# Gate attention of an RGCN with (node, query) pairs on the partitions, in place of features

## Chip, cores and metric

One Trainium2 chip, one core. The metric is the device time of one execution of the whole program in microseconds (us). What is measured is the whole four-layer network; the change touches its first layer's graph part alone.

## What is computed

The network adds eight blocks to x (256 nodes x 768 features). The first is two rounds of a relational graph convolution, each followed by a gate that lets every node attend to the 64 queries of its group. The 256 nodes form B = 8 groups of 32.

```python
def _gate(h, q, Wg, bg, Wq, bq):              # h: 256 x 768, q: 8 x 64 x 768
    h3 = h.reshape(B, N, F)                   # B = 8, N = 32, F = 768
    hg = einsum('bnf,gf->bng', h3, Wg[:, :F])
    qg = einsum('blf,gf->blg', q, Wg[:, F:]) + bg
    attn = sigmoid(hg[:, :, None, :] + qg[:, None, :, :])
    qi = einsum('bnlf,blf->bnf', attn, q)     # sum over the 64 queries l
    alpha = sigmoid(einsum('bnf,gf->bng', h3, Wq[:, :F]) + einsum('bnf,gf->bng', qi, Wq[:, F:]) + bq)
    return alpha * tanh(qi) + (1.0 - alpha) * h3
...
h = relu(_rgcn(x, ...)); h = _gate(h, query_embs, Wg, bg, Wq, bq)
h = relu(_rgcn(h, ...)); h = _gate(h, query_embs, Wg, bg, Wq, bq)
```

attn has 8 x 32 x 64 x 768 = 12.6 million elements in each gate, 98,304 on each of 128 partitions.

## The kernel before

The program is written out by hand for five engines: one function per stage and engine (`..._sync`, `..._pe`, `..._act`, `..._vec`, `..._pool`), each engine works through its own list in order, and semaphores with named points carry every dependency. Nothing is planned at run time. All DMAs are issued by SyncE in one order.

**Matmuls.** A weight of 128 x 768 (a "tile") lands in `raw`, ScalarE copies it to `WH` in fp32r (`feed_act`, L277), and VectorE (`feed_vec`, L286) or GpSimd (`feed_pool`, L293) writes the rest into `WL`. A product is then three fp32r matmuls of 256 or 512 columns per k-tile (`three_T`, `three_N`, through `mm`, L344). Four tiles of WH and WL are held; a unit of three tiles is one DMA of 1152 KB, and six units are held (`load_units`, L300). A plain fp32 matmul, such as the one with `ident`, shows in the trace as two matmul records.

**First stage** (`adj_*`, L567 to L677): counts of edges become adjacency matrices on TensorE; then `gates` (L585, L612) computes qg transposed, 6 x (128 features x 512 queries), and ScalarE adds bg. It stays in SBUF as `qgT`.

**Gate** (`gate_*`, L786 to L950), called twice. Features lie on the partitions, and hT, hgT, qiT are 6 x (128 x 256 nodes). `gate_h` makes hgT with 108 matmuls of 256 columns. Then 48 blocks of 32 nodes x 64 queries (6 feature tiles x 8 groups, 2048 columns each) go through five steps:

1. `gate_add` (L934): hg, broadcast over queries, plus qg, broadcast over nodes, into one of four buffers TB; 40 blocks by GpSimd, every sixth by VectorE (`GADD`).
2. ScalarE takes the sigmoid in two halves of 1024 columns into PSUM (`attend`, L833).
3. VectorE multiplies each half, from PSUM, by the queries back into TB (`attend`, L880).
4. TensorE adds eight slices of the block with `ident` as the weight, so that 64 queries become 8 (8 fp32 matmuls of 256 columns).
5. VectorE reduces those 8 (`finish`, L891).

After the 48 blocks, h and qi are split into two fp32r parts, and TensorE makes the 216 matmuls of the two halves of Wq into three banks (`products`, L808). Sigmoid, tanh and three VectorE operations per pair of tiles give the new h. `rgcn_*` of the second layer (L696, L735, L765), or `l0ffn_*` after the second gate, follows.

Of the kernel before, what the change touches and what calls it, by code (L numbers as in the profile page):

```python
# [5 lines left out]
P = 128  # L6
# [10 lines left out]
D = 768  # L17
# [15 lines left out]
def _cols():  # L33
    at = 0
    for name, n in [
        ("g0b1", 6), ("g0b2", 6), ("g0bg", 6), ("g0bq", 6),
# [6 lines left out]
        ("ident", 128), ("iota", 768), ("pidx", 2), ("lt8", 64), ("eps", 1),  # L43
    ]:
# [108 lines left out]
def build(nc, dr, out):  # L153
    ctx = ExitStack()
    with ctx:
# [9 lines left out]
        WH, WL = sb("WH", NPAIR * TILE, FR), sb("WL", NPAIR * TILE, FR)  # L165
        rowbuf = [sb(f"r{i}", 1024) for i in range(NROW)]
# [5 lines left out]
        NM = sb("NM", 512)  # L172
        C1 = sb("C1", 512)
# [4 lines left out]
        with nc.sbuf_tensor("pad", [P, 8192], F32), nc.sbuf_tensor("AS", [P, 3072], FR) as AS, \  # L178
                nc.sbuf_tensor("XS", [P, 3072], FR) as XS, nc.sbuf_tensor("GS", [P, 3072], FR) as GS:
            pass  # L180
# [13 lines left out]
        sems = [pe, act, vec, pool, hi, lo, log, *landed, *rowin, x_in, cols_in, edges_in, query_in, lora_in, stored]  # L194
# [119 lines left out]
        ROWS = ["f0bv", "f0bom", "f0bf2", "g1as1", "g1ad1", "g1b1", "g1as2", "g1ad2", "g1br2", "g1be2", "g1b2", "g1g2",  # L314
# [246 lines left out]
        qgT = wk(3072, k=6, n=512)  # L561
        qh, ql = (v[:, :].rearrange("p (k n) -> p k n", k=6) for v in (AS, XS))
        Cr = wk(6144, r=3, m=2, n=256)
# [3 lines left out]
        def adj_sync():  # L567
# [5 lines left out]
            load_units(FIRST["f0q"])  # L573

        def adj_pe():
# [9 lines left out]
            def gates(f0, f1):  # L585
# [14 lines left out]
            gates(4, 6)  # L600

        def adj_act():
            A.wait_ge(query_in, "queries")
            feed_act(gq + NPAIR - 1)
            for k in range(6):
                act_upper(qh[:, k, :], qT[:, k, :], "q", k)
            A.wait_ge(pe, "onehot", NEDGE_T - 1)
# [4 lines left out]
            def gates(f0, f1):  # L612
                act_gemm(gq, f1, lambda f: A.e.activation(
                    qgT[:, f, :], ps("qg", f), ACT.Identity, bias=col("g0bg", f, 1)).then_inc(*act("qg", f)), f0)

            gates(0, 4)
# [5 lines left out]
            gates(4, 6)  # L622

        def adj_vec():
# [14 lines left out]
            for j in (1, 3, 5):  # L639
                vec_copy(Cr[:, j // 2, j % 2, :], ps("acc", j)[:, 0:256], "Cr", j)  # L640
            vec_ln("ln0", x3, xn3, D, lambda m: V.wait_ge(x_in, "x"))
# [1994 lines left out]
```

## Time and profile before

| | us |
|---|---|
| median of 3 runs | 1686.85 (1683.33 to 1693.76) |
| profiled execution | 1687.04 |
| its span, first to last instruction | 1685.1 |
| outside the span | 1.9 |
| mean granted TensorE clock | 0.942 |
| TensorE busy | 1512.8 (90%) |
| VectorE busy | 1142.4 (68%) |
| ScalarE busy | 778.6 (46%) |
| GpSimd busy | 443.9 (26%) |
| bytes moved | 166 MB, 99 GB/s |

The two gates take about 222 us each, from about 137 and 432 us of the span. Times are from one profiled execution. A busy time of TensorE sums modelled spans of pipelined matmuls; where the number of matmuls and the time from start to start are known, the pace is read from those.

### The profile page before, as it was taken

The numbers are of one execution on the slowest core, as the hardware profiler recorded it, in microseconds if no ns is written. First come the engines' busy times: TensorE is split into PE (matmuls) and PEld (weight loads), VectorE is DVE, ScalarE is ACT, GpSimd is POOL, SyncE is SP. The second block draws the span as 40 slices with busy tenths as digits, with TensorE's granted clock in tenths as the row PEclk, the third lists the DMA queues.
The fourth block names the chain that finished last, engine by engine and source line by source line (L and its number), as shares of the span: only waits on it lengthen the run. The fifth ranks groups of instructions, "written<-read, shape, count | busy, mean of one in ns | idle before, by whom it ended". The sixth has DMA issues, their size and how long they took to land.

```text
span 1685.1 us, 24025 instructions
## 1 busy us (share of the span) xinstructions
PE 1512.8 (90%) x9962; PEld 1382.6 (82%) x9962; DVE 1142.4 (68%) x1958; ACT 778.6 (46%) x1210; POOL 443.9 (26%) x159
## 2 busy tenths in 40 slices
PE   7998999999999998979878799957899999967798
PEld 5897888889878888848878699855799999967786
DVE  7546998654699876675575666474666777768545
ACT  2435555443555545444445355442445445425343
POOL 3105888400589840010445200402100000010100
PEclk8999999999999999989999799977999999985899
DMA  6142000024200003403330535314345555232100
GB/s 278 60 166 85 1 29 1 21 93 169 85 1 29 1 6 117 151 1 128 135 132 20 207 141 176 125 43 155 113 141 182 185 184 181 86 151 83 66 1 19
DMA packets 23154, 166.25 MB, mean 99 GB/s; under 512 B 2675, under 2 KB 2803, under 8 KB 7046
## 3 DMA queue, kind: packets, MB, share of 16 engines
q1 hardware_dynamic: 23046, 164.72, 27.5%
q8 instruction: 79, 1.29, 0.3%
q14 instruction: 29, 0.24, 0.0%
HBM read 163.92 MB, written 0.79 MB: 98 GB/s over the span
## 4 chain that ended last, share of the span: by engine, by line
PE 71%; DVE 17%; POOL 5%; ACT 5%; issue 2%; DMA 0%; SPq 0%; DVEq 0%; POOLq 0%
PE PS L347 66%; POOL WK L945 3%; DVE WK L887 2%; PE PS L352 2%; DVE WL L290 2%; DVE WK L1507 2%; PE PS L581 1%; POOL WL L297 1%; DVE WK L1528 1%; ACT WH L283 1%; DVE SM L1085 1%; PE PS L444 1%; ACT PS L843 1%; DVE XS L469 1%; DVE SM L519 1%
## 5 line engine op out<-in xcount | busy, mean ns | idle before, releaser
L290 DVE TENSOR_TENSOR WL<-w,WH 128x768 fp32r<-128x768 f32 x327 | 338.0, 1041 | 218.3 <-ACT WH L283 215.8
L347 PE MATMUL PS<-XS,WH 128*128 128x256 f32 (+1 forms) x2472 | 468.8, 289 | 10.8 <-DVE XS L469 9.1
L283 ACT ACTIVATE WH<-w 128x768 fp32r<-128x768 f32 x381 | 316.8, 841 | 293.8 <-PE PS L347 279.8
L347 PEld LDWEIGHTS PS<-XS,WH 128*128 128x128 f32 x2472 | 391.9, 193 | 16.9 <-issue 9.6
L945 POOL TENSOR_TENSOR WK<-XN,WK 128x2048 f32<-128x2048 f32 x80 | 301.0, 3794 | 257.9 <-ACT XN L458 215.3
L347 PE MATMUL PS<-XS,WL 128*128 128x256 f32 x1218 | 348.0, 286 | 0.0
L347 PE MATMUL PS<-WK,cp 128*128 128x256 f32 x1536 | 336.4, 380 | 10.4 <-DVE WK L894 10.4
L347 PEld LDWEIGHTS PS<-WK,cp 128*128 128x128 f32 x1536 | 290.2, 190 | 56.0 <-DVE WK L894 17.4
L843 ACT ACTIVATE PS<-WK 128x1024 f32<-128x1024 f32 x192 | 191.3, 1021 | 142.4 <-POOL WK L945 116.2
L887 DVE TENSOR_TENSOR WK<-PS,WK 128x1024 f32<-128x1024 f32 x192 | 225.5, 1215 | 35.6 <-ACT PS L843 35.6
L347 PEld LDWEIGHTS PS<-XS,WL 128*128 128x128 f32 x1218 | 235.4, 193 | 0.0
L297 POOL TENSOR_TENSOR WL<-w,WH 128x768 fp32r<-128x768 f32 x54 | 103.7, 1940 | 293.6 <-ACT WH L283 293.6
L347 PE MATMUL PS<-WH,GS 128*128 128x256 f32 x720 | 134.7, 285 | 6.4 <-DVE GS L469 6.4
L347 PE MATMUL PS<-WK 64*128 64x256 f32 (+5 forms) x452 | 117.1, 413 | 6.8 <-DVE WK L461 3.1
L347 PEld LDWEIGHTS PS<-WH,GS 128*128 128x128 f32 x720 | 114.4, 193 | 8.1 <-DVE GS L469 6.7
L347 PEld LDWEIGHTS PS<-WK 128*128 128x128 f32 (+2 forms) x452 | 77.8, 219 | 35.2 <-issue 19.4
L347 PE MATMUL PS<-WL,GS 128*128 128x256 f32 x360 | 102.4, 284 | 0.0
L352 PE MATMUL PS<-cp,WK 128*128 128x128 f32 x284 | 53.6, 327 | 46.5 <-DVE SM L1547 14.5
L347 PE MATMUL PS<-WH,XS 128*128 128x256 f32 x480 | 90.3, 285 | 4.9 <-DVE XS L469 3.8
L347 PE MATMUL PS<-GS,WH 128*128 128x256 f32 x432 | 83.0, 293 | 8.0 <-issue 3.6
L2284 POOL TENSOR_TENSOR WK<-WK,r 128x768 f32<-128x768 f32 x2 | 4.3, 2157 | 324.7 <-ACT WK L458 324.7
L352 PEld LDWEIGHTS PS<-cp,WK 128*128 128x128 f32 x284 | 38.7, 169 | 61.7 <-DVE WK L1096 16.1
(224 smaller groups left out, 1995.3 us busy)
## 6 DMA issues: line engine op xcount, KB each, us to landing
w<-f2W_in SPq DMA_DIRECT2D x40, 1152.0 KB, 5.4
w<-Wrel_in SPq DMA_DIRECT2D x12, 1152.0 KB, 5.4
w<-f1Wi_in SPq DMA_DIRECT2D x8, 1152.0 KB, 5.2
w<-f1Wo_in SPq DMA_DIRECT2D x8, 1152.0 KB, 5.1
w<-f3Wqkv_in SPq DMA_DIRECT2D x6, 1152.0 KB, 15.4
w<-f2Ws_in SPq DMA_DIRECT2D x5, 1152.0 KB, 5.4
w<-Wroot_in SPq DMA_DIRECT2D x4, 1152.0 KB, 11.4
w<-Wgh_in SPq DMA_DIRECT2D x4, 1152.0 KB, 5.4
```

The source lines that it names most:

```text
L283: A.e.activation(w_hi(i), w_raw(i), ACT.Copy).then_inc(*hi("w", i))
L290: V.e.tensor_tensor(w_lo(i), w_raw(i), w_hi(i), ALU.subtract).then_inc(*lo("w", i))
L297: G.e.tensor_tensor(w_lo(i), w_raw(i), w_hi(i), ALU.subtract).then_inc(*log("w", i))
L347: ins = T.e.matmul(o, l, r, start=i == 0 and first, stop=i == n - 1 and last, skip_group_check=lint)
L352: return T.e.transpose(o, i, ident[0:n, 0:n])
L444: ins = T.e.matmul(b[:, 0:256], ident, iota[:, 0:256], start=True, stop=True)
L469: V.e.tensor_tensor(l, src, h, ALU.subtract).then_inc(*vec("lower", *name))
L519: V.e.bn_stats(sm((name, "st", m), 18)[:, 6 * c:6 * c + 6], x3[:, m, 256 * c:256 * (c + 1)]).then_inc(*vec())
L843: A.e.activation(SP3[j % 3], B[:, 16 * h:16 * (h + 1), :], ACT.Sigmoid).then_inc(*act("sig" + n, j))
L887: V.e.tensor_tensor(B[:, 16 * h:16 * (h + 1), :], SP3[j % 3], q2, ALU.mult).then_inc(*vec("prod" + n + "h", j))
L945: q.e.tensor_tensor(TB[i % NTB], hv, qv, ALU.add).then_inc(*sem("sum" + n, i))
L1507: V.e.tensor_tensor_reduce(g.tmp[:, i * C:(i + 1) * C], g.xl[:, m, h * C:(h + 1) * C], row(r)[:, h * C:(h + 1) * C], 1.0, 0.0, ALU.mult, A ...
```

## The change

It replaces steps 1 to 5 and what feeds them.

- **Layout.** A unit u is 4 nodes x 32 queries on the 128 partitions, and 1536 columns: two halves of the 64 queries x 768 features. There are 64 units per gate, 8 for each group b.
- **Sums by a product.** For each group, 128 rows are gathered in `GR[b % 2]` in fp32r: 64 rows of qg (upper and lower part of 32 queries, both query halves side by side) and 64 of hg (upper and lower part of 32 nodes, each repeated twice). `select` multiplies them by 128 x 128 of the 0/1 matrix `PK`: three matmuls of 512 columns give hg + qg of a unit in three PSUM banks.
- **Sigmoid** (`attend`): one ScalarE instruction of 1536 columns from PSUM to one of six SBUF buffers `SG`.
- **Product with the queries** (`gate_mult`): in place, SG times `GQ[b % 2]`, both in SBUF; the units with u % 3 == 1 (21 of 64) by GpSimd, the other 43 by VectorE.
- **Query sums** (`sums`): four plain fp32 matmuls per unit, each with a 128 x 32 slice of the 0/1 matrix `zsum` as weight, 384 columns, and its output in another group of 32 PSUM partitions of one bank. After 8 units the bank is copied out (`sum_out`), and `turn_q` makes the transposed qi of 32 nodes with six fp32 matmuls of 32 columns (weight QA, 128 x 128). `sums` runs `LAG` = 4 units behind `select`.
- **Moved.** The products of the hidden state with half of Wq (108 matmuls, `gate_q`) go ahead of the units, interleaved with the first three `select`; their results go through VectorE into aT, and are added to the rest at the end. hg is computed with nodes on the partitions (`pe_gemm_N`).
- **qg** is computed with queries on the partitions in the first stage (216 matmuls of 256 columns, in place of 108 of 512), split by ScalarE and VectorE, and stored in HBM by 32 DMAs. For each group SyncE issues four DMAs: GQ (786 KB), 64 rows of qg (393 KB) and twice 32 rows of hg, repeated (196 KB each).
- C1 and NM1 (used from the second layer on) are computed by GpSimd after the second gate, since PK lies in their place; rows f0bv, f0bom and f0bf2 are loaded after the last `select`.

```diff
+            load_units(gq + 6)
+            L.e.dma_start(XN[:, 0:1024], dr["pick"]).then_inc(*pick_in("pick"))
+            load_row("g0bg", 768)
+            load_units(gq + 24)
+            for m in range(4):
+                L.wait_ge(vec, "lower", "qg", 512, m)
+                for a in range(2):
+                    for g in range(4):
+                        L.e.dma_start(qgr[2 * m + g // 2, a, :, g % 2, :],
+                                      qgs[32 * g:32 * g + 32, a, m, :].bitcast(F32)).then_inc(*qg_out())
+            qg_out.also("qg")
...
+            def queries(c0, c1):
+                bs = [bank(("qg", c0, m), (vec, "qgf", c0, m)) for m in range(4)]
                 T.wait_ge(pool, "lower", "q", 5)
-                pe_gemm_T("qg", gq, f0, f1, lambda k: (qh[:, k, :], ql[:, k, :]), lambda f: (act, "qg", f))
-
-            gates(0, 4)
+                for c in range(c0, c1, 256):
+                    i = gq + c // 128
+                    T.wait_ge(log, "w", i + 1)
+                    wh, wl = (v.rearrange("p (t k c) -> p t k c", t=2, k=6) for v in (w_hi(i, 2), w_lo(i, 2)))
+                    for m in range(4):
+                        ms = slice(m * P, (m + 1) * P)
+                        for k in range(6):
+                            ins = mm(bs[m][:, c - c0:c - c0 + 256],
+                                     three_N(wh[:, :, k, :], wl[:, :, k, :], (qh[:, k, ms], ql[:, k, ms])), k == 0, k == 5)
+                        ins.then_inc(*pe("qg", c, m))
...
+        NU = 64
+        NSG = 6
+        LAG = 4
+        SG = [wk(at, n=1536) for at in (0, 1536, 3072, 4608, 14336, 15872)]
+        SP2 = [PS[:, 512 * (2 + 3 * i):512 * (5 + 3 * i)] for i in range(2)]
+        GR = [RT[:, 1536 * i:1536 * (i + 1)] for i in range(2)]
+        GQ = [wk(11264 + 1536 * i, n=1536) for i in range(2)]
+        HG = AS[:, :].rearrange("p (a m f) -> p a m f", a=2, m=2)
+        QA = wk(7680, n=384)
+        zsum = col("zsum")
+        fold = col("fold").rearrange("p (h n) -> p h n", h=2)
...
+        def by_pool(u):
+            return u % 3 == 1
...
+            def queries(b):
+                if before(b) is not None:
+                    o, d = before(b)
+                    for u in range(8 * d + 5, 8 * d + 8):
+                        L.wait_ge(*prod(o, u))
+                L.e.dma_start(GQ[b % 2], dr["qrep"][b]).then_inc(*qin[b % 2](n, b))
+            def rows(b):
...
+                L.wait_ge(qg_out, "qg")
+                L.e.dma_start(GR[b % 2][0:64, :].bitcast(F32), qgr[b].rearrange("a l h f -> (a l) (h f)")).then_inc(*gin[b % 2]())
+                m, r = b // 4, 32 * (b % 4)
+                L.wait_ge(vec, "lower", "hg" + n, 0, m)
+                L.wait_ge(vec, "lower", "hg" + n, 512, m)
+                for a in range(2):
+                    L.e.dma_start(g[64 + 32 * a:96 + 32 * a, :, :].bitcast(F32), HG[r:r + 32, a, m, :].bitcast(F32).unsqueeze(1).broadcast_to(
+                        (32, 2, 768))).then_inc(*gin[b % 2]())
+                gin[b % 2].also(n, b)
+            load_units(last + 18)
+            L.wait_ge(pe, "w", last - 1)
+            queries(0)
+            queries(1)
+            load_units(nxt + 6)
+            rows(0)
+            rows(1)
+            load_units(nxt + 12)
+            for b in range(2, 8):
+                queries(b)
+                rows(b)
...
+            def gate_q(f):
+                b = bank_at(f % 2, ("qp" + n, f), (vec, "qp" + n, f))
+                T.wait_ge(lo, "w", qh_ + f)
+                wh, wl = w_hi(qh_ + f), w_lo(qh_ + f)
+                for k in range(6):
+                    ks = slice(k * P, (k + 1) * P)
+                    ins = mm(b[:, 0:256], three_T(wh[:, ks], wl[:, ks], gs_at(k)), k == 0, k == 5)
+                ins.then_inc(*pe("w", qh_ + f))
+            def select(u):
+                b, j = divmod(u, 8)
+                if j == 0:
+                    T.wait_ge(gin[b % 2], n, b)
+                for i in range(3):
+                    o = bank_at(2 + 3 * (u % 2) + i, ("sg" + n, u, i), (act, "sig" + n, u))
+                    ins = T.e.matmul(o, PK[:, j * P:(j + 1) * P], GR[b % 2][:, 512 * i:512 * (i + 1)], start=True, stop=True)
+                ins.then_inc(*pe("sel" + n, u))
+            def sums(u):
+                b, j = divmod(u, 8)
+                o = bank_at(b % 2, ("qs" + n, b), (vec, "qa" + n, b)) if j == 0 else ps("qs" + n, b)
+                T.wait_ge(*prod(n, u))
+                for g in range(4):
+                    ins = T.e.matmul(o[32 * g:32 * (g + 1), 0:384], zsum[:, 28 - 4 * j:60 - 4 * j],
+                                     SG[u % NSG][:, 384 * g:384 * (g + 1)], start=j == 0, stop=j == 7,
+                                     skip_group_check=True)
+                ins.then_inc(*pe("sum" + n, u))
+            def turn_q(b):
+                T.wait_ge(vec, "qa" + n, b)
+                o = bank_at(b % 2, ("qi" + n, b), (vec, "qi" + n, b))
+                for k in range(6):
+                    ins = mm(o[:, 32 * k:32 * (k + 1)], [(QA[:, (k % 3) * P:(k % 3 + 1) * P], fold[:, k // 3, :])])
+                ins.then_inc(*pe("qi" + n, b))
+            turn[0] = 2
+            pe_gemm_N("hg" + n, gh, 6, 768, gs_at, lambda c, m: (vec, "lower", "hg" + n, c, m),
+                      lambda k: T.wait_ge(vec, "lower", "hid" + n, k))
+            T.wait_ge(act, "pick")
+            gate_q(0)
+            gate_q(1)
+            select(0)
+            gate_q(2)
+            select(1)
+            gate_q(3)
+            select(2)
+            gate_q(4)
+            gate_q(5)
+            select(3)
+            for u in range(LAG, NU):
+                select(u)
+                sums(u - LAG)
+                if u - LAG > 8 and (u - LAG) % 8 == 1:
+                    turn_q((u - LAG) // 8 - 1)
+            for u in range(NU - LAG, NU):
+                sums(u)
+            turn_q(7)
...
+            def attend(u):
+                A.wait_ge(pe, "sel" + n, u)
+                if u >= NSG:
+                    A.wait_ge(pe, "sum" + n, u - NSG)
+                elif u == 4:
+                    A.wait_ge(pe, "w", qh_ + 5)
+                A.e.activation(SG[u % NSG], SP2[u % 2], ACT.Sigmoid).then_inc(*act("sig" + n, u))
...
+            for u in range(NU):
+                if not by_pool(u):
+                    gate_mult(V, vec, n, u)
+                if u in (0, 1, 2, 3):
+                    q_out(u + 2)
+                if u in (6, 9, 12, 15):
+                    feed_vec(qq_ + (6, 9, 12, 15).index(u) + 1)
+                if u % 8 == 4 and u >= 12:
+                    sum_out(u // 8 - 1)
+                if u % 8 == 7 and u >= 15:
+                    q_in(u // 8 - 1)
+            sum_out(7)
+            q_in(7)
...
+                V.wait_ge(pe, "w", qq_ + c + 1)
+                V.e.tensor_tensor(aT[:, c:c + 2, :], aT[:, c:c + 2, :], two(ps("al" + n, c // 2)),
+                                  ALU.add).then_inc(*vec("pre" + n, c))
+                qv, hv = tq[:, c:c + 2, :], hT[:, c:c + 2, :]
+                V.wait_ge(act, "alpha" + n, c)
...
+        def gate_mult(q, sem, n, u):
+            q.wait_ge(act, "sig" + n, u)
+            q.wait_ge(qin[u // 8 % 2], n, u // 8)
+            q.e.tensor_tensor(SG[u % NSG], SG[u % NSG], GQ[u // 8 % 2], ALU.mult).then_inc(*sem("prod" + n, u))
...
+            load_row("f0bv", 768, (pe, "sel2", 63))
...
+    q = i["L0_gnn_query_embs"].reshape(8, 2, 32, D)
+    a["qrep"] = np.tile(q.transpose(0, 2, 1, 3).reshape(8, 32, 2 * D), (1, 4, 1))
+    pick = np.zeros((P, 32, 32), np.float32)
+    for l in range(32):
+        pick[[l, 32 + l], :, l] = 1.0
+        pick[[64 + l, 96 + l], l, :] = 1.0
+    a["pick"] = pick.reshape(P, 1024)
...
+    zsum = np.zeros((P, 60), np.float32)
+    fold = np.zeros((P, 2, 32), np.float32)
+    for p in range(P):
+        zsum[p, 28 + p // 32] = 1.0
+        fold[p, p // 32 % 2, p % 32] = 1.0
```

## Rows read from the trace of the kernel before

**Rows 1.** The page, parts 1 and 4: TensorE, and the chain's shares by engine.

```profile
PE 1512.8 (90%) x9962; PEld 1382.6 (82%) x9962; DVE 1142.4 (68%) x1958; ACT 778.6 (46%) x1210; POOL 443.9 (26%) x159
...
PE 71%; DVE 17%; POOL 5%; ACT 5%; issue 2%; DMA 0%; SPq 0%; DVEq 0%; POOLq 0%
```

**Rows 2.** Windows of the first gate, then of the second's steady part; busy us.

```profile
core 0: us, PE busy (x) PEld busy (x) DVE busy (x) ACT busy (x) POOL busy (x), PEclk, DMA share, GB/s
...
160.00:235.70 75.70, 71.06 (x320) 60.14 (x320) 73.70 (x69) 44.17 (x45) 66.23 (x17) 1.00 0.05 16
...
235.70:325.80 90.10, 90.05 (x416) 78.96 (x416) 75.17 (x80) 50.10 (x52) 68.98 (x20) 1.00 0.00 1
...
532.00:622.00 90.00, 89.96 (x416) 78.96 (x416) 75.19 (x80) 50.10 (x52) 69.00 (x20) 1.00 0.00 1
```

**Rows 3.** The chain in time, 0 to 560 us: start, us, what.

```profile
38.33 16.81 PE PS L347 x72
...
199.07 4.19 DVE WL L290
...
205.91 3.73 PE PS L347 x16
...
235.72 90.07 PE PS L347 x416
...
340.37 11.04 PE PS L347 x90
...
359.50 69.82 PE PS L347 x504
```

**Rows 4.** The chain in time, 590 to 670 us.

```profile
636.70 13.20 PE PS L347 x108
```

**Rows 5.** Groups of instructions by form: count, busy us, mean ns, idle before.

```profile
L945 POOL TENSOR_TENSOR WK<-XN,WK 128x2048 f32<-128x2048 f32 x80 | 301.0, 3794 | 257.9 <-ACT XN L458 215.3 <-PE PS L347 42.6
...
L347 PE MATMUL PS<-WK,cp 128*128 128x256 f32 x1536 | 336.4, 380 | 10.4 <-DVE WK L894 10.4
...
L843 ACT ACTIVATE PS<-WK 128x1024 f32<-128x1024 f32 x192 | 191.3, 1021 | 142.4 <-POOL WK L945 116.2 <-DVE WK L945 15.9 <-DVE WK L887 8.6
...
L887 DVE TENSOR_TENSOR WK<-PS,WK 128x1024 f32<-128x1024 f32 x192 | 225.5, 1215 | 35.6 <-ACT PS L843 35.6
...
L283 ACT ACTIVATE WH<-w 128x768 fp32r<-128x768 f32 x381 | 316.8, 841 | 293.8 <-PE PS L347 279.8 <-DVE X L2275 8.9 <-DVE X L992 5.1
...
L461 DVE COPY WK<-PS 128x512 f32<-128x512 f32 x29 | 19.9, 687 | 38.0 <-PE PS L347 30.7 <-PE PS L352 7.2
```

**Rows 6.** The same view: the forms nearest to operations of the change.

```profile
L1778 POOL TENSOR_TENSOR X<-X,r 128x1536 f32<-128x1536 f32 x2 | 6.8, 3424 | 9.9 <-DVE X L1755 9.9
...
L347 PE MATMUL PS<-cp,XT 128*128 128x8 f32 x72 | 8.2, 253 | 0.0
...
L2272 DVE TENSOR_TENSOR WK<-WK 128x1536 f32<-128x1536 f32 x1 | 1.8, 1759 | 0.0
...
L465 ACT ACTIVATE GS<-WK 128x1536 fp32r<-128x1536 f32 x1 | 1.5, 1486 | 2.9 <-POOL WK L1379 2.9
```

**Rows 7.** Timeline of TensorE at 206 us: start, us, what.

```profile
205.91 1.99 PE L347 MATMUL PS<-WK,cp 128*128 128x256 f32 x8 [0.95 <-DVE WK L894]
```

**Rows 8.** Timeline of TensorE, 722 to 740 us.

```profile
726.92 2.13 PE L347 MATMUL PS<-WK 128*64 128x256 f32 x8
```

**Rows 9.** Timeline of all engines, 195 to 212 us.

```profile
191.66 15.07 POOL L945 TENSOR_TENSOR WK<-XN,WK 128x2048 f32<-128x2048 f32 x4
...
198.98 4.27 DVE L290 TENSOR_TENSOR WL<-w,WH 128x768 fp32r<-128x768 f32 x1
```

**Rows 10.** Line 290: count, duration ns min/median/max.

```profile
L290 DVE TENSOR_TENSOR WL<-w,WH x327: 936/958/4279, 67.7 to 1673.9; 128x768 fp32r<-128x768 f32 x164
```

**Rows 11.** Timeline of SyncE: issues.

```profile
1.65 0.43 SPq L570 DMA_DIRECT2D X<-x_in  x1
...
138.78 10.90 SPq L309 DMA_DIRECT2D w<-Wroot_in  x2
```

**Rows 12.** The page, part 6: issues, KB each, us to landing.

```profile
w<-Wgh_in SPq DMA_DIRECT2D x4, 1152.0 KB, 5.4
```

More of the change, by code:

```diff
@@ L150, in wait_ge, with build @@
             self.seen[id(sem)] = value
[L153 removed]
+def build(nc, dr, out, qgr):
     ctx = ExitStack()
@@ L172, in build @@
         NM = sb("NM", 512)
+        with nc.sbuf_tensor("PK", [P, 1024], FR) as PK:
+            pass
         C1 = sb("C1", 512)
@@ L610, in adj_act, with queries @@
             act_sqrt("ln0")
[L612 to L616, printed above, removed]
+            def queries(c0, c1):
+                for m in range(4):
+                    A.wait_ge(vec, "qgf", c0, m)
+                    act_upper(qgs[:, 0, m, c0:c1], qgf[:, m, c0:c1], "qg", c0, m)
+            feed_act(gq + 6)
+            queries(0, 512)
             for r in (0, 2):
@@ L793, in gate_h @@
+            turn_q(7)
+            bs = [bank_at(2 + j, ("al" + n, j), (vec, "pre" + n, 2 * j)) for j in range(3)]
+            for f in range(6):
+                o = bs[f // 2][:, (f % 2) * 256:(f % 2) * 256 + 256]
+                T.wait_ge(lo, "w", qq_ + f)
+                wh, wl = w_hi(qq_ + f), w_lo(qq_ + f)
                 for k in range(6):
                     if f == 0:
-                        T.wait_ge(vec, "lower", "hid" + n, k)
+                        T.wait_ge(vec, "lower", "qi" + n, k - k % 2)
@@ L808, in products @@
-            def products(t0, bs, first, at, before):
-                for f in range(6):
-                    o = bs[f // 2][:, (f % 2) * 256:(f % 2) * 256 + 256]
-                    T.wait_ge(lo, "w", t0 + f)
-                    wh, wl = w_hi(t0 + f), w_lo(t0 + f)
-                    for k in range(6):
-                        if f == 0:
-                            before(k)
-                        ks = slice(k * P, (k + 1) * P)
-                        ins = mm(o, three_T(wh[:, ks], wl[:, ks], at(k)), first and k == 0 and f % 2 == 0,
-                                 not first and k == 5, True)
-                    ins.then_inc(*pe("w", t0 + f))
@@ L1376, in l0ffn_pool @@
         def l0ffn_pool():
+            G.wait_ge(pe, "sel2", 63)
+            G.wait_ge(vec, "Cn")
+            G.e.tensor_copy(C1[:, :], Cn[:, :]).then_inc(*pool())
+            G.wait_ge(cols_in, "cols")
+            G.wait_ge(pool)
+            for m in range(2):
+                G.e.tensor_tensor(C13[:, m, m * P:(m + 1) * P], C13[:, m, m * P:(m + 1) * P], ident,
+                                  ALU.add).then_inc(*pool())
+            G.wait_ge(pool)
+            G.e.tensor_scalar(NM1[:, :], C1[:, :], 0.0, BIG, ALU.is_equal, ALU.mult).then_inc(*pool("NM1"))
             G.wait_ge(vec, "mixT", 5)
@@ L2632 @@
     out = nc.dram_tensor("out", (N, D), F32, kind="ExternalOutput").ap()
-    build(nc, dr, out)
+    qgr = nc.dram_tensor("qg_rows", (8, 2, 32, 2, D), F32, kind="Internal").ap()
+    build(nc, dr, out, qgr)
     r = _run(nc, [{k + "_in": v for k, v in arrays.items()}], core_ids=[0])
```

248 lines of the change are left out of this document (102 added, 146 removed).

## The prediction

> **What bounds the kernel now.** I read the page first: TensorE is busy 90% of the span and carries 71% of the chain that ended last [rows 1]. A busy share is an average over stages, so the chain in time and the windows of the first gate came next. The attention of 48 blocks ends in one piece of 416 fp32 records in 90.07 us without a gap [rows 3], and the window over the same time shows TensorE busy 90.05 of 90.10 us with VectorE at 75.17, GpSimd at 68.98 and ScalarE at 50.10 [rows 2]. The second gate has the same steady part [rows 2]. So the step with `ident` sets the pace: 90.07 / 416 = 0.2165 us per record of 256 columns, 16 records per block, 3.46 us per block. Before that, from 160 to 235.7 us, 320 records (20 blocks) take 75.7 us, 3.79 us per block [rows 2]: there TensorE waits once in a while, 3.73 us of matmuls alternating with other pieces, one of them a weight split of 4.19 us on VectorE [rows 3]. With the first two blocks, the attention lasts about 173 us per gate (90 + 76 + some 8).
>
> That split deserves a look, since the change makes many operations of its kind. It takes 0.96 us as a rule and up to 4.28 [rows 10]. At 198.98 us it takes 4.27 while GpSimd works through four adds without a pause, 15.07 us or 3.77 each [rows 9]. VectorE's products, which read PSUM and one SBUF buffer, do not suffer beside the same adds: 1215 ns on average over 192 [rows 5]. So what waits is a VectorE operation with two SBUF inputs, for the GpSimd operation under way, and then GpSimd waits for it. The two engines take turns by whole instructions. The Trainium skill, page "SBUF — State Buffer", section "SBUF: two separate sides", states this as a port pair that is locked for a whole instruction; this trace agrees, by the 4.27 us.
>
> **TensorE's work in a unit.** The attention has the 64 units on every engine, so I cost one unit, then multiply.
>
> `select`: three fp32r matmuls of 512 columns. The first stage has 72 of that kind in 16.81 us [rows 3], 0.2335 each: 0.70 us.
>
> `sums`: four fp32 matmuls of 384 columns, two records each. Records of 384 columns should cost 1.5 x 0.2165 = 0.325 us. The weights are 32 columns wide and the four outputs lie on four groups of partitions. No row shows two such matmuls next to each other, so the cost lies between bounds: all eight records in a row, 2.60 us; or all four matmuls at once, two records deep, 0.65 us. Between them is a third way. The two records of one matmul use the same columns of the array with different weights, so the second follows the first; if matmuls start in order, the next group's first record can only run beside the second record of the one before. That makes five slots for eight records (A1; A2 with B1; B2 with C1; C2 with D1; D2): 5 x 0.325 = 1.62 us. I take this, as the one that needs neither a reordering nor a refusal to overlap.
>
> The Trainium skill, page "TensorE: Matmul & The Clock Gate", Part 3 on packing, says that outputs on different groups of 32 PSUM partitions let matmuls run side by side, three of them 2.38 times as fast as in a row, and also that matmuls start and end in program order. Its first statement alone gives the rival "all at once" below, both together give the five slots; no run here shows either yet.
>
> Changes between 128-wide and narrower weights: eight records of 256 columns with narrower operands, with two such changes, span 2.13 us [rows 8], eight plain ones with one start 1.99 [rows 7], so 0.14 for one more; a unit has two. Bounds 0 and 0.15 each; I take 0.1 each, 0.20.
>
> `turn_q`: 12 short records per 8 units. Seventy-two records of 8 columns took 8.2 us [rows 6], 0.114 each: 1.37 us per group, 0.17 per unit.
>
> Sum: 0.70 + 1.62 + 0.20 + 0.17 = 2.69 us, x 64 = 172 us. Before: 173 us.
>
> **The other engines in a unit.** ScalarE: a 1536-column instruction took 1.49 us [rows 6]; the 1024-column sigmoid takes 1.02 [rows 5]. GpSimd: 3.42 us for 1536 columns; VectorE: 1.76 [rows 6]. Side by side they would need 2 x 1.76 = 3.5 us and 3.42 us per three units, 1.2 per unit. But both operands of `gate_mult` lie in SBUF, so the turns of [rows 9] apply: (2 x 1.76 + 3.42) / 3 = 2.31 us per unit. That is below 2.69, so it hides behind TensorE, and with four units between `select` and `sums` (10 us) single waits are covered too. If TensorE were faster, it would be the floor: 148 us a gate. VectorE's other work, eight copies of 384 columns and eight of 192, costs at most 16 x 0.69 = 11 us a gate by the 512-column copy [rows 5] and reads PSUM, so it runs beside GpSimd.
>
> **Around the units, per gate.** hg keeps its 108 matmuls (13.20 us for such a set [rows 4]). The 108 of `gate_q` only move ahead of the units; the last 108 take 13.2 after them. The wait for weights between two such sets stays (ScalarE 0.84 [rows 5], VectorE 0.96 [rows 10]). The first `select` needs group 0's rows: two stores of hg rows of 196 KB behind 393 KB of qg. A 1152 KB load takes 5.4 us [rows 12], so 786 KB some 4 to 5, partly behind two loads that SyncE issues until 149.7 us [rows 11]. `gate_q` of tiles 0 and 1, 2 x 2.2 us, covers most. At the end of the units there is one chain more: copy, `turn_q`, copy, upper, lower, at most 4 x 0.69 and 0.2 for latencies, 3 us against about 1.2 before (325.8 to the next products); and the tail after the products, 8.1 us before (340.37 + 11.04 to 359.50 [rows 3]), gets one VectorE addition more, 0.7. I take +3 for all of it, between +1 and +8. Gain of the units: 1. So +2 per gate, +4 for two.
>
> **First stage.** 216 x 0.122 = 26.4 us in place of 108 x 0.2335 = 25.2: +1.2. The additional splits end in a chain of about 2 us (three operations of at most 0.69) that ScalarE now waits for before it writes GS, behind matmuls already queued. I take +1, bounds 0 and 3. SyncE's 32 stores at 0.43 us each [rows 11] occupy it 14 us. Behind them stand the weight loads of the third relation and of all that follows, needed some 40 us later: nothing. If that cover were gone, up to 14 us. Moving C1 and NM1 from VectorE to GpSimd frees a few us off the path: nothing.
>
> The DMAs for a group, 1.57 MB or about 8 us by [rows 12], have a group's time of 8 x 2.7 = 21 us, in the second buffer. Cost nothing; only when units took under 1 us would they show.
>
> **Sum.** 1687.0 (profiled execution) + 4 + 2 = 1693. The median of the runs shown is 0.2 below the profiled one, so the forecast for it is the same, 1693. "Within 1%" means 1670 to 1704, about what a measurement of this kernel can tell from no change.
>
> **Rivals.**
>
> *A: five slots, as above.* 1693. Its own bounds: 0 for the changes of width, -26; 0.2 more per unit for weight loads that stay uncovered, +26; +10 for the ends. 1667 to 1729. Chance 0.45.
>
> *B: no overlap (slower).* The eight records run in a row, 0.975 us more per unit; 62 per gate: 1693 + 125 = 1818. It decides from the point where `sums` takes more than about 1.75 us (then 1% is gone). For it: the two records of a matmul already run strictly one after the other, and no row shows an overlap. Against: the columns are disjoint. Chance 0.30.
>
> *C: all four groups at once.* 1.72 us of TensorE per unit; then the turns of VectorE and GpSimd set 2.31. 64 x 2.31 = 148 in place of 172, and up to 9 more because the first four units now hide under `gate_q`: about 30 per gate, 1693 - 60 = 1633. For it: by the skill's first statement. Against: two records per matmul, in order. Without the turns it would be ScalarE's 1.49 and 1540 or so, which [rows 9] speak against. Chance 0.20.
>
> *D: an exposed transfer or order of queues.* TensorE's work is as in A, but each group begins with a wait of 2 to 4 us because GR or GQ arrive late: 16 groups, +30 to +60, some 1740. SyncE issues them in order with weight loads; they have 21 us. Chance 0.05.
>
> **Numbers.** Faster by over 1%: C, and 0.03 of A: 0.23. Within 1%: 0.30 of A. Slower: the rest of A (0.12), B and D: 0.47. The range goes from C to B, since leaving either out leaves 2 or 3 in 10, and the uncertainty of A lies inside: 1630 to 1835. A's own range is 1667 to 1729.
>
> **What the changed profile would show.** The starts of the eight narrow records of a unit decide: 0.325 us apart means B, pairs that start together and 1.6 us in all mean A, four starts at once C. With A or B, TensorE is busy throughout the units and the time for a group of 8 is 21 or 29 us; with C, TensorE waits for VectorE or GpSimd, and a group takes 18. VectorE's `gate_mult` should show durations from 1.76 up to about 5 us, GpSimd's from 3.4 to 5; if both keep their bare durations while they overlap, my reading of the turns is wrong. The first stage should end within 3 us of before. The forecast fails above all if a 32-wide record doesn't cost 1.5 times a 256-column one, or if changing widths empties the array for longer than 0.15 us.

## The result

The changed kernel takes 1719.6 us (median of 4 runs, 1715.1 to 1728.6), beside 1685.1 us (4 runs, 1682.7 to 1693.8) for the kernel before on the same chip: ratio 1.020, 95% interval 1.014 to 1.026. It is slower by 34 us. The forecast was 1693, within 1630 to 1835, and 1667 to 1729 for the case that it rested on. The time lies in both ranges, but the sign was not called: "slower by over 1%" had the largest share of the chances, most of it for another mechanism (B), and the point stood at no change. What was measured is the overlap of rival C with a wait that no rival had.

The profiled execution is the shortest of the four, 1715.1 us with a span of 1713.3. The page, parts 1 and 4:

```profile
PE 1446.5 (84%) x10134; PEld 1216.7 (71%) x10134; DVE 1102.1 (64%) x1798; ACT 767.2 (45%) x1127; POOL 320.0 (19%) x125
...
PE 63%; DVE 27%; ACT 6%; issue 2%; POOL 2%; DMA 0%; SPq 0%; DVEq 0%; POOLq 0%
```

TensorE is down to 84% busy, from 90% [rows 1], and its part of the chain is down from 71% to 63%; VectorE's is up from 17% to 27%. So TensorE is less loaded, and the kernel takes longer.

The chain in time gives the stages. First the changed kernel (start, us, what), pieces of the first gate and then the end of the second:

```profile
137.80 0.42 ACT GS L476
...
140.91 15.57 PE PS L358 x108
...
163.13 0.69 PE PS L901 x3
...
353.93 2.01 PE PS L358 x12
...
357.86 12.49 PE PS L358 x90
...
372.21 0.61 DVE XT L1039
...
382.20 67.85 PE PS L358 x504
```

```profile
691.33 0.69 DVE WK L1046
```

and these are pieces of the kernel before that were not shown ahead of the prediction:

```profile
134.88 0.42 ACT GS L465
...
326.98 11.05 PE PS L347 x90
...
430.66 0.42 ACT GS L465
```

```profile
651.52 0.69 DVE WK L932
```

The second gate of the changed kernel begins behind the last split of the hidden state, at 451.8 us.

| stage | before, us | after, us | difference |
|---|---|---|---|
| up to the first gate | 135.3 | 138.2 | +2.9 |
| first gate, to the next stage's matmuls | 224.2 (to 359.5) | 244.0 (to 382.2) | +19.8 |
| convolution between | 71.6 (to 431.1) | 69.6 (to 451.8) | -2.0 |
| second gate, to its last addition | 221.1 (to 652.2) | 240.2 (to 692.0) | +19.1 |
| everything after | 1032.9 | 1021.3 | -11.6 |

The last line is nearly the same code (only C1, NM1 and three rows are made or loaded there in another way). In the profiles of the eight experiments below, whose code behind the gates is that of the changed kernel, the same stretch takes 1021.4 to 1031.0 us (in e3 its start is the end of the last addition, 562.66 of 1589.7). So some 10 us there belong to the execution, and most of the 11.6 can't be put down to the change. The gates lost 19 to 20 us each, 39 us in all.

Inside the first gate, 137.80 + 0.42 to 163.13 is hg with two tiles of `gate_q`; 163.13 to 353.9 holds the units and the other four tiles (8.4 us); the rest is the end. The same parts of the kernel before are bounded by 135.3, 152.4 (the first record with `ident`), 325.8 and 359.5. With the 13.2 us of the `gate_q` products taken out of both, the beginning takes 20.4 against 17.1, the units 182.4 against 173.4, the end 28.3 against 20.5.

**What a group of eight units looks like.** The chain again, from one wait for a copy to the next:

```profile
203.86 2.77 PE PS L358 x12
206.63 1.44 PE PS L901 x3
208.07 1.44 PE PS L909 x8
...
214.68 1.46 ACT WK L968
...
216.16 10.64 DVE WK L1052 x3
226.80 0.48 DVE WK L472
...
227.33 2.77 PE PS L358 x12
```

It closes in 23.5 us: `turn_q` (12 records), `select`, `sums`, more of both, then a sigmoid, 10.64 us of VectorE's products, VectorE's copy of the sums, and `turn_q` again. For about half of the time the chain is on VectorE, for half on TensorE and ScalarE. Neither hides behind the other. The windows say the same (busy us of PE, PEld, DVE, ACT and POOL, instruction count in brackets, then the granted clock as a share of full speed, DMA share, GB/s):

```profile
138.20:148.20 10.00, 7.29 (x40) 7.32 (x41) 3.99 (x5) 3.17 (x6) 0.00 (x0) 0.66 0.72 261
...
203.90:206.60 2.70, 2.70 (x13) 2.70 (x14) 0.00 (x0) 0.00 (x0) 0.00 (x0) 0.50 0.00 0
...
203.80:227.30 23.50, 18.28 (x100) 8.50 (x100) 15.79 (x10) 12.35 (x9) 7.99 (x2) 0.79 0.25 68
...
250.50:275.60 25.10, 17.30 (x100) 8.08 (x100) 19.08 (x8) 11.62 (x8) 13.45 (x3) 0.84 0.24 63
```

From 203.8 to 227.3 us TensorE is busy 18.3, VectorE 15.8, ScalarE 12.4 and GpSimd 8.0 of 23.5 us, and TensorE's granted clock is 0.79. None is full.

The wait has a second price. TensorE stands still for 7.9 us before `turn_q` (the longest wait in the list below), and its granted clock is then 0.50, the lower level of 1.2 GHz. `turn_q`, four `select` and three `sums` take 10.8 us in the chain above (203.86 to 214.66). In e3 below, where TensorE does not stop and is granted 1.00, the same pieces take 7.3. By this estimate 3.5 us of this group's 23.5 are the low clock and not the standing still; by the same sum over the pieces from `turn_q` to the sigmoid it is 2.5 us in the group at 250.5 and 1.5 at 318.5. No run changed the clock alone.

The longest waits from 168 to 353 us (engine and line waited for, us in total, times, longest):

```profile
DVE WK L1052 <- ACT WK L968: 54.0, 19, 7.1
...
PE PS L358 <- DVE WK L472: 39.3, 7, 7.9
```

VectorE waits 54 us for sigmoids, 19 times, and TensorE waits 39 us for VectorE's copies, 7 times.

**The sums.** TensorE's timeline, one `sums` of the changed kernel:

```profile
256.88 0.85 PE L909 MATMUL PS<-WK,cp 128*32 128x384 f32 x8
```

The matmuls of the same set that have started by 257.10 us (count, ns min/median/max):

```profile
L909 PE MATMUL PS<-WK,cp x4: 510/510/510, 256.9 to 256.9; 128*32 128x384 f32 x4
```

Eight records of 384 columns span 0.85 us, of which about 0.5 is the modelled length of the last one. The starts are two: four records within 0.03 us, then four more 0.33 us later. That is the pattern of rival C, all four groups of columns at once, not the five slots of the forecast. (The records don't name their matmul. That the first four belong to four matmuls follows from e4, where records on one group start 0.33 us apart.)

**The turns.** VectorE's timeline, then GpSimd's over the same time:

```profile
250.37 1.74 DVE L1052 TENSOR_TENSOR WK<-WK 128x1536 f32<-128x1536 f32 x1
...
256.23 1.76 DVE L1052 TENSOR_TENSOR WK<-WK 128x1536 f32<-128x1536 f32 x1 [4.12 <-ACT WK L968]
...
260.14 14.98 DVE L1052 TENSOR_TENSOR WK<-WK 128x1536 f32<-128x1536 f32 x4 [1.89 <-ACT WK L968]
```

```profile
258.52 3.49 POOL L1052 TENSOR_TENSOR WK<-WK 128x1536 f32<-128x1536 f32 x1 [10.15 <-ACT WK L968]
...
263.55 9.96 POOL L1052 TENSOR_TENSOR WK<-WK 128x1536 f32<-128x1536 f32 x2 [1.54 <-ACT WK L968]
```

Alone, VectorE's product takes 1.74 to 1.76 us and GpSimd's 3.49. From 258.5 us on they meet: four of VectorE's take 14.98 us, two of GpSimd's 9.96. Four times 1.76 plus two times 3.4 is 13.9, and GpSimd's product from 258.5 to 262.0 holds the first of the four up by 1.9: 15.8 by strict turns, where 14.98 was measured and four products alone would take 7.0. The Trainium skill, page "SBUF — State Buffer", section "SBUF: two separate sides", states the lock for a whole instruction; this trace agrees again, with 14.98 us for four.

### The profile page after: what moved, and what is told of

It reads as the page before. It is cut to its first block, busy times and chain, and to the rows that moved or that the text cites. A ratio compares the mean times of both kernels' runs of the same rounds, so it can differ in the third digit from the quotient of the medians.

```text
span 1713.3 us, 24172 instructions
## 1 busy us (share of the span) xinstructions
PE 1446.5 (84%) x10134; PEld 1216.7 (71%) x10134; DVE 1102.1 (64%) x1798; ACT 767.2 (45%) x1127; POOL 320.0 (19%) x125
## 4 chain that ended last, share of the span: by engine, by line
PE 63%; DVE 27%; ACT 6%; issue 2%; POOL 2%; DMA 0%; SPq 0%; DVEq 0%; POOLq 0%
PE PS L358 52%; DVE WK L1052 10%; PE PS L901 4%; PE PS L909 3%; PE PS L363 2%; DVE WL L301 2%; ACT WK L968 2%; DVE WK L1624 1%; PE PS L603 1%; POOL WL L308 1%; DVE WK L1645 1%; DVE WK L472 1%; DVE SM L1192 1%; ACT GS L476 1%; PE PS L455 1%
## 5 line engine op out<-in xcount | busy, mean ns | idle before, releaser
L358 PE MATMUL PS<-XS,WH 128*128 128x256 f32 x2436 | 446.3, 286 | 15.0 <-DVE XS L480 10.6
L301 DVE TENSOR_TENSOR WL<-w,WH 128x768 fp32r<-128x768 f32 x327 | 317.4, 980 | 210.6 <-ACT WH L294 208.2
L358 PEld LDWEIGHTS PS<-XS,WH 128*128 128x128 f32 x2436 | 383.8, 194 | 19.1 <-issue 12.5
L1052 DVE TENSOR_TENSOR WK<-WK 128x1536 f32<-128x1536 f32 x86 | 243.1, 2855 | 106.8 <-ACT WK L968 106.8
L968 ACT ACTIVATE WK<-PS 128x1536 f32<-128x1536 f32 x128 | 184.9, 1452 | 183.5 <-PE PS L901 183.5
L1052 POOL TENSOR_TENSOR WK<-WK 128x1536 f32<-128x1536 f32 x42 | 172.4, 4108 | 428.9 <-ACT WK L968 428.8
L358 PE MATMUL PS<-WH,GS 128*128 128x256 f32 x864 | 165.8, 291 | 15.2 <-DVE GS L480 6.3
L358 PEld LDWEIGHTS PS<-WH,GS 128*128 128x128 f32 x864 | 141.0, 198 | 17.3 <-DVE GS L480 6.7
L901 PE MATMUL PS<-RT,PK 128*128 128x512 f32 x384 | 139.0, 476 | 0.1
L901 PEld LDWEIGHTS PS<-RT,PK 128*128 128x128 f32 x384 | 71.5, 215 | 85.0 <-issue 73.7
L909 PE MATMUL PS<-WK,cp 128*32 128x384 f32 x1024 | 121.9, 556 | 7.4 <-DVE WK L1052 7.4
L358 PE MATMUL PS<-cp,WK 128*128 128x32 f32 x192 | 39.8, 374 | 81.1 <-DVE WK L472 81.1
L358 PEld LDWEIGHTS PS<-WK 128*128 128x128 f32 (+2 forms) x452 | 76.0, 215 | 33.5 <-issue 18.3
L363 PE MATMUL PS<-cp,WK 128*128 128x128 f32 x284 | 53.1, 325 | 49.4 <-DVE SM L1664 14.9
```

The lines of the kernel that those rows point to most:

```text
L301: V.e.tensor_tensor(w_lo(i), w_raw(i), w_hi(i), ALU.subtract).then_inc(*lo("w", i))
L358: ins = T.e.matmul(o, l, r, start=i == 0 and first, stop=i == n - 1 and last, skip_group_check=lint)
L363: return T.e.transpose(o, i, ident[0:n, 0:n])
L901: ins = T.e.matmul(o, PK[:, j * P:(j + 1) * P], GR[b % 2][:, 512 * i:512 * (i + 1)], start=True, stop=True)
L909: ins = T.e.matmul(o[32 * g:32 * (g + 1), 0:384], zsum[:, 28 - 4 * j:60 - 4 * j], SG[u % NSG][:, 384 * g:384 * (g + 1)], start=j == 0, sto ...
L968: A.e.activation(SG[u % NSG], SP2[u % 2], ACT.Sigmoid).then_inc(*act("sig" + n, u))
```

## Experiments

Each experiment starts from the changed kernel, if nothing else is said. The theory after the result, T: the four column groups run at once, so TensorE has time to spare; a unit costs 2.31 us by the turns of VectorE and GpSimd; on top comes a wait once per group that I had not looked for. TensorE stands at `turn_q`, five units into the next group, until VectorE has made the product of unit 8b + 12 and the copy behind it. Meanwhile nothing beyond unit 8b + 13 has been selected, so VectorE then runs dry for `turn_q`, a `select` and a sigmoid. The rivals stand in the expectation of each run.

### e1: turn_q later

```diff
-                if u - LAG > 8 and (u - LAG) % 8 == 1:
+                if u - LAG > 8 and (u - LAG) % 8 == 5:
                     turn_q((u - LAG) // 8 - 1)
             for u in range(NU - LAG, NU):
                 sums(u)
+                if u == NU - 3:
+                    turn_q(6)
```

> The changed kernel with turn_q four units later in TensorE's order (after the sums of unit 8b+5 in place of 8b+1), nothing else. Theory T (turns of VectorE and GpSimd by whole instructions set 18.5 us per group of 8 units, and TensorE's wait for sum_out at turn_q adds some 4.6 us per group, because no unit is selected meanwhile): the wait for the copy at turn_q goes, a group takes 18.5 to 19 us in place of 23.1, 14 groups gain 4.6 us, so some 65 us less than the changed kernel: 1650 to 1660, ratio to before 0.98. Rival R1 (the turns alone cost 2.9 us per unit, and the wait at turn_q only shows it): no change, 1715 to 1720. Rival R2 (late rows of GR or GQ set the pace of a group): no change either, with waits for DMA in front of every eighth select.

Measured: 1654.1 us, ratio to before 0.9815 (0.976 to 0.987), against 1.020 for the changed kernel. One moved call is worth 65 us, as expected. (In the profiled executions the two gates gain 70 us, from 244.0 and 240.2 to 210.6 and 204.1, and the stretch behind them takes 6 us more; that the total hit the 65 so closely is in part luck.) The 64 sigmoids of the first gate (count, ns min/median/max, first and last start in us), the changed kernel and then e1:

```profile
L968 ACT ACTIVATE WK<-PS x64: 1444/1451/1475, 165.3 to 349.1; 128x1536 f32<-128x1536 f32 x64
```

```profile
L970 ACT ACTIVATE WK<-PS x64: 1442/1452/1474, 168.3 to 315.8; 128x1536 f32<-128x1536 f32 x64
```

183.8 us for 63 steps, 2.92 each, become 147.5 us, 2.34 each; the turns alone give 2.31. The same wait of VectorE, in e1's list of waits, is down from 54 us to 9:

```profile
DVE WK L1054 <- ACT WK L970: 9.2, 8, 1.9
```

R1 and R2 fall: neither the turns nor the transfers had set the 2.9. What the call no longer costs is the standing still and the low clock behind it together; this run does not part them.

### e2: no product on GpSimd

```diff
         def by_pool(u):
-            return u % 3 == 1
+            return False
```

> The changed kernel with all 64 gate_mult of a gate on VectorE, none on GpSimd; turn_q stays where it is. Theory T: without turns every product takes 1.76 us; a group needs 8 x 1.76 + 0.48 + 0.37 + splits = 15.3 us of VectorE and the wait at turn_q adds about 4.5: 20 us in place of 23.1, 50 us less than the changed kernel: 1665 to 1675. Rival R3 (the two engines really work side by side and the long durations are an artefact of the trace): 21 more products of 1.76 us on VectorE, 37 us per gate more where VectorE sets the end: up to 1790, and in no case under 1715.

Measured: 1647.3 us, ratio 0.9775 (0.971 to 0.984), 72 us less than the changed kernel where 50 were expected. R3, that the two engines work side by side, is out: it forbade anything below 1715. Taking a second engine's help away makes the kernel faster. The sigmoids are 2.39 us apart:

```profile
L968 ACT ACTIVATE WK<-PS x64: 1443/1453/1477, 168.0 to 318.3; 128x1536 f32<-128x1536 f32 x64
```

I had expected 2.5. The wait at `turn_q` stays, but with shorter products in front of the copy it is probably shorter too: in this run's chain `turn_q` takes 2.77 us at first, then 2.04 and 1.52, so that TensorE's clock falls less. That is a reading of the trace and was not tested.

### e3: both

> Both edits together: all gate_mult on VectorE, and turn_q four units later. Theory T: VectorE alone sets the pace, 15.3 us per group in place of 23.1, 16 x 7.8 = 125 us less than the changed kernel: 1590 to 1600, ratio to before 0.945. R1 with R3: no gain over the changed kernel. If the two costs overlap rather than add, the result is near that of the better single edit.

Measured: 1591.0 us, ratio 0.9436 (0.938 to 0.949), 94 us less than before and 129 less than the changed kernel. The two costs nearly add up: 65.5 and 72.4 are 138, 9 more than the 129. First the sigmoids (1.87 us apart), then the group of VectorE's products over both gates (busy us, mean ns, idle before):

```profile
L970 ACT ACTIVATE WK<-PS x64: 1444/1454/1476, 166.2 to 284.3; 128x1536 f32<-128x1536 f32 x64
```

```profile
L1054 DVE TENSOR_TENSOR WK<-WK 128x1536 f32<-128x1536 f32 x128 | 217.7, 1760 | 8.9 <-ACT WK L970 8.9
```

128 products of 1760 ns, 8.9 us of idle time ahead of them in both gates. A window of 30 us in the first gate:

```profile
228.00:258.00 30.00, 30.00 (x203) 13.03 (x201) 29.54 (x22) 23.61 (x17) 0.00 (x0) 1.00 0.39 105
```

TensorE 30.0, VectorE 29.5 of 30: both are full, at full clock. It is not VectorE alone that sets the pace, as I had expected: from 213.67 to 275.11 us the chain lies on TensorE without a break, 14.78 us per group, beside 14.9 of VectorE. And once, in the second gate, a transfer of hg rows stands in the chain (start, us, what):

```profile
437.93 8.45 DMA RT<-AS
```

TensorE's waits for such rows come to 6.5 us in this run at most; the changed kernel's list of waits has none. A further cut would presumably have to take from TensorE and VectorE both, and bring the rows earlier.

### e4: the four matmuls of a unit on one column group

The query sums come out mixed up in this run; the work of every engine is the same. (`[...]` stands for what was left out of the line.)

```diff
-                    ins = T.e.matmul(o[32 * g:32 * (g + 1), 0:384], zsum[...], SG[...], start=j == 0, stop=j == 7,
+                    c = j % 4
+                    ins = T.e.matmul(o[32 * c:32 * (c + 1), 0:384], zsum[...], SG[...], start=j < 4 and g == 0, stop=j > 3 and g == 3,
```

> The changed kernel, but the four matmuls of sums(u) all write the same group of 32 PSUM partitions (group u % 4), so that none can run beside another; the sums are then mixed up, with the same work everywhere else. Theory T says that the four groups run at once in the changed kernel: two starts 0.33 us apart in place of eight. Here the eight records should stand in a row, 0.33 us apart, 2.6 us for a unit in place of 0.78, and TensorE needs 3.7 us per unit: 29 us per group in place of 23.1, some 90 to 100 us more, 1810 to 1820. If the changed kernel's simultaneous starts were only the record's, the time would stay at 1715 to 1720.

Measured in one run: 1824.5 us, 109 us more of span than the changed kernel. The same piece of TensorE's timeline:

```profile
256.72 2.77 PE L910 MATMUL PS<-WK,cp 128*32 128x384 f32 x8
```

2.77 us in place of 0.85 for the same eight records: 7 steps of 0.33 in place of one. This is what rival B would have been. Its unit was right: 2.69 + 0.975 = 3.67 us, and the sigmoids of this run stand 3.66 apart (165.49 to 396.23 us for 63 steps). The total, 1824, lies a little above B's 1818 and above the 1810 to 1820 expected here.

### e6a and e6b: two column groups, in two orders

e3 as the base. A B A B uses group `2 * (j % 2) + g % 2`, A A B B group `2 * (j % 2) + g // 2`.

> e3, with the four matmuls of sums(u) on two groups of PSUM partitions in the order A B A B (A and B change with u); the sums are then mixed up, the work is the same. If the chip lets the first halves of neighbouring matmuls on different groups go together and then the second halves, as the record of four groups shows it, the starts come in pairs, four slots of 0.33 us: 1.3 us for a unit in place of 0.65 plus the end; TensorE then needs 2.3 us per unit and sets the time: 40 us per gate more, about 1670. If strict order held between halves of one matmul (five slots for four groups, as forecast), it would be A1, A2 with B1, B2, and again: 5 or more slots.

(With A B A B, other than the expectation says, the fold of `turn_q` adds the same parts as before, so the sums are right. With A A B B they are mixed up, with the same work.)

> As the one before, but in the order A A B B. If a matmul can't pass an earlier one, only the last half of the second A runs beside the first half of B: seven slots of 0.33 us, 2.3 us, TensorE 3.3 us per unit: about 100 us per gate more than e3, 1790 to 1800. If matmuls may pass each other, it is four slots as with A B A B, about 1670.

Measured in one run each: 1659.3 and 1663.2 us, near the 1670 expected for four slots and far from the 1790 to 1800 for strict order. TensorE's timeline, A B A B and then A A B B:

```profile
236.01 1.48 PE L910 MATMUL PS<-WK,cp 128*32 128x384 f32 x8
```

```profile
237.17 1.49 PE L910 MATMUL PS<-WK,cp 128*32 128x384 f32 x8
```

And the matmuls of the A A B B set that have started by 237.40 us:

```profile
L910 PE MATMUL PS<-WK,cp x2: 510/510/510, 237.2 to 237.2; 128*32 128x384 f32 x2
```

Both take three steps of 0.33 us and a last record: four slots, with two records starting in each. The order in which the kernel lists the matmuls makes no measurable difference. With A A B B, strict order would have needed seven slots and about 100 us per gate more than e3 (5 x 0.325 x 64), so the first record of B must run beside the first of A although other records of A come earlier in the kernel's list. What lets it pass, and how far ahead it can come from, these runs don't say; nor do the records show in what order they reached the engine. The Trainium skill, page "TensorE: Matmul & The Clock Gate", Part 3, calls matmuls strictly first in, first out; the 1.49 us of A A B B does not fit that for fp32 matmuls on different column groups, taken in the kernel's order, and the measurement decides. Its statement that such matmuls run side by side holds, by 0.85 against 2.77 us.

### e7: one product in eight on GpSimd

```diff
         def by_pool(u):
-            return False
+            return u % 8 == 1
```

> e3, with one gate_mult in eight given back to GpSimd (u % 8 == 1). Theory T (turns): the shared access is held 3.42 us in place of 1.76 for each such unit, 1.66 us more per group: 7 x 1.76 + 3.42 = 15.7 against 14.1 us, and a group of e3 takes 14.8; so about 1 to 1.5 us more per group, 15 to 25 us slower than e3: 1605 to 1615. Rival R3 (side by side): VectorE has 1.76 us less per group, so no slower than e3, 1580 to 1591.

Measured: 1619.3 us, ratio 0.9585 (0.954 to 0.963), 28 us above e3 (25 by the two ratios), a little more than the 15 to 25 expected. R3 allowed 1591 at most and is out again. Even one product in eight costs time.

```profile
L970 ACT ACTIVATE WK<-PS x64: 1442/1452/1472, 165.3 to 296.2; 128x1536 f32<-128x1536 f32 x64
```

2.08 us between sigmoids in place of 1.87: 0.20 more per unit, 1.6 per group, and 3.42 - 1.76 = 1.66 us for one product held longer. I had subtracted some slack of VectorE that isn't there: in e3 it is full too.

### e5: the end of a gate

On top of e3, VectorE and ScalarE deal with tiles 0 to 3 before they turn to the weights of the next stage.

```diff
+            pre(0)
+            pre(2)
             for c in range(0, 6, 2):
+                if c == 4:
+                    then()
+                    pre(4)
```

(`pre(c)` is the addition of the products to aT; ScalarE's list is reordered likewise.)

> On top of e3: at the end of each gate, the additions of the last products for tiles 0 to 3 and their sigmoids go ahead of the weights of the next stage, and only the third pair of tiles follows them. Theory T2 (the end of a gate is three times a chain of addition, sigmoid, product, addition, 2.65 us each, all behind the last weight split, since VectorE works in order): two of the three chains move beside TensorE's last products, 5 to 7 us less in the first gate, 3 to 5 in the second: 1579 to 1583. Rival: the chains were waiting for the products anyway, the time stays at 1589 to 1592.

Measured: 1589.5 us, ratio 0.9422 (0.936 to 0.948). Against e3's 0.9436 (0.938 to 0.949) that is no difference that can be measured, and the time is the one that the rival gave (1589 to 1592), not T2's 1579 to 1583. The profiles part the two gates: the first takes 3.7 us less than in e3 (176.2 against 179.9), the second 0.5 more (174.6 against 174.1). The chain of e5 at the first gate's end:

```profile
305.95 0.70 DVE WK L1053
...
308.89 2.61 DVE WL L301 x3
...
311.50 0.61 DVE XT L1041
...
315.61 14.51 PE PS L358 x69
```

From 305.95, the third step of the first chain, to the next stage's matmuls stand 9.7 us. Two of the three chains did move beside TensorE's last products, but then VectorE spends 2.61 us on three weight splits at one go and only then begins the last chain, and it is this that the next stage waits for. In the second gate there was little to move. In e3 the chains already begin beside the products (first line; the products end at 559.0), and in e5 the 108 records of the products took longer (second line; 13.9 us in e3):

```profile
554.52 0.61 DVE XT L1041
```

```profile
541.14 15.71 PE PS L358 x108
```

So T2 describes the first gate, at about half of its size, and the rival the second. Whether the splits could go behind the last chain was not tried.

## Why the prediction was right or wrong

**What bounded the kernel before, and the price of its parts.** The reading that TensorE sets the pace at 3.46 us per block was not tested directly, and nothing after contradicts it.

**`select`, width changes, `turn_q`.** 0.70 + 0.20 us forecast; e3 shows 0.90 per `select` with its changes of width. `turn_q` costs 1.46 us per group where 1.37 was forecast, but 2.77 where TensorE had stood still before and was granted 0.50 of its clock. These terms held. With eight records in a row their sum gave 3.67 us per unit, and e4 measured 3.66.

**`sums`: the step that failed.** The term is 1.62 us per unit, five slots, by the sentence "if matmuls start in order, the next group's first record can only run beside the second record of the one before." The condition does not hold: four records start within 0.03 us. `sums` took 0.78 us from its first start to the next `select` and not 1.62 (rival C: 0.65). With it went "it hides behind TensorE", said of the turns: TensorE needed less than they did, and they came to the surface. I gave the case without reordering 0.45 and C 0.20, from an argument about order for which no row spoke. A A B B, with four slots where order would have needed seven, shows that the argument fails in general here and not only for four groups.

**The turns.** 2.31 us per unit as the floor once TensorE is fast: 2.34 in e1. That term was right, to 1%, from rows of the kernel before alone [rows 6, 9]. But I drew only half of the conclusion: 1.76 for all on VectorE is less than 2.31, so once TensorE is fast the split in three is itself a loss, and the prediction never says so. Its remark that without the turns C would be set by ScalarE's 1.49 us, "1540 or so", is a slip of its own: C gives TensorE 1.72 us, which is more, and by the same sum that makes about 1569. e3, without GpSimd's products, took 1.87 us per unit and 1591.

**The missed wait.** With C and its floor the kernel should have taken 1633; it took 1720. "with four units between `select` and `sums` (10 us) single waits are covered too" is the second statement that failed. It was true of the products and never tried against `turn_q`, whose wait looks back across a group at VectorE's place in its list. The depth that matters at such a wait is how many units have been selected beyond the one that VectorE must finish first, and that was one. It cost 0.58 us per unit (2.92 - 2.34), 36 us in the first gate, part of it through the clock that TensorE was granted after standing still. This was none of my rivals; D had the form (a wait per group) and named the transfers, for which the changed kernel shows no wait. They would show "only when units took under 1 us", I wrote; in e3, at 1.87 us per unit, one stands in the chain.

**The ends.** +3 per gate forecast, between +1 and +8. Measured in the first gate: beginning +3.3, end +7.8, 11.1 in all and outside the bounds. In the beginning TensorE stands 2.7 us before hg (before the change: 1.8) and 2.2 us behind it, until hg has been copied and the first weights of `gate_q` have been split. The matmuls of hg themselves hardly changed. They take 15.6 us for 108 and not the 13.2 of a set at full clock, but the kernel before shows 15.3 at the same place, also at a lowered clock (0.89 in the window below; 0.82 from 140.9 to 156.5 us in the changed kernel):

```profile
137.10:152.40 15.30, 14.79 (x109) 14.62 (x110) 12.00 (x9) 9.47 (x14) 7.92 (x2) 0.89 0.38 114
```

At the end, copy to products took 4.0 us against 1.2 (forecast 3); the products 12.49 for 90 records at a granted clock of 0.85, against 11.05 at 1.00 before; and the tail 11.8 against 8.1, where 0.7 more was forecast. The tail's error is an order again: [rows 3] gave its length, and I added one addition, where the new addition turned three sigmoids that had followed each other into three chains that VectorE works through one by one.

**First stage.** +2 forecast, +2.9 measured, in one execution each; with the experiments the same code ends between 137.6 and 140.7 us. That the 32 stores and the loads queued behind them cost nothing fits this, but was not tested.

**The sum.** Per unit of the first gate, TensorE was 0.84 us cheaper than forecast (1.62 - 0.78), of which the turns' floor let 0.38 through (2.69 - 2.31), and the wait took 0.58 back. By these terms the units cost 13 us per gate more than forecast, and by the trace of the first gate 10 (182.4 against 172); the ends cost 8 more. Over two gates that is some 36 us; the stretch behind the gates gave back 11.6, most of it no effect of the change. That the time falls inside A's own range, 1667 to 1729, is the sum of these errors and so luck for A: neither its slots nor its ends were what happened.

## What to carry to other kernels

Before handing VectorE's work to GpSimd, look at where the operands lie: with two SBUF inputs the two engines took turns here, and a product given to GpSimd held VectorE up for longer (3.42 us) than VectorE needed to do it itself (1.76). At every point where an engine waits in the middle of a pipeline for one that is behind it, count how many units are still in flight beyond the one waited for. One was not enough here, and with the wait four units later (e1) no new cost showed. Look also at the clock behind such a wait: TensorE's work after it ran at the lower level. The changed layout was worth 94 us once both were mended (e3), and looked like a loss of 34 without.

## What the runs showed of the hardware

Four fp32 matmuls whose outputs lie on four groups of 32 PSUM partitions run at once: 0.85 us for eight records of 384 columns, against 2.77 on one group and 1.48 on two. The eight records start as four and then, 0.33 us later, four more. On two groups A A B B is as fast as A B A B, 1.49 against 1.48 us. A VectorE product of 1536 columns with both inputs in SBUF lasts 1.74 us alone and up to 5.0 beside a GpSimd product, and GpSimd's lasts 3.4 alone and up to 5.1. Twelve records of `turn_q` that took 1.46 us at full clock took 2.77 at a granted clock of 0.50, after TensorE had stood still for 7.9 us.

The profile of e3, from which the time after the gates was taken, ends its second gate here:

```profile
561.97 0.69 DVE WK L1048
```
